# A two-layer decoder on one core: the second self-attention rewritten with its scores made twice, so that exponentials come out already turned

**Profiler page.** The page is one execution under the profiler, slowest core; times in us unless marked ns, Lnnn a source line. Parts: engine busy times, 40 slices in busy tenths (PEclk is TensorE's granted clock), DMA queues, the critical chain, the costliest instruction groups (busy, mean ns, idle before and its releaser), DMA issues. The chain is left out here.

```text
span 1163.5 us, 17812 instructions
## 1 busy us (share of the span) xinstructions
PE 981.9 (84%) x5380; PEld 753.3 (65%) x5380; DVE 842.9 (72%) x1761; ACT 776.2 (67%) x2013; POOL 364.5 (31%) x484
## 2 busy tenths in 40 slices
PE   6899998565998258888637999999999996499997
PEld 3566665554886145555425888888888885278886
DVE  6899998764668458888895777777777775646665
ACT  5999999163664269999535767666776664256664
POOL 5300000411776210000243332232223223067774
PEclk9655555678997679999867999999999997699999
DMA  9000000001420462220000000000000000054442
GB/s 352 13 1 1 1 1 1 1 1 58 160 82 1 73 91 30 25 27 0 0 1 0 1 1 2 1 2 1 2 1 1 1 1 1 8 165 132 127 130 65
DMA packets 33452, 45.35 MB, mean 39 GB/s; under 512 B 6187, under 2 KB 20063, under 8 KB 32991
## 3 DMA queue, kind: packets, MB, share of 16 engines
q1 hardware_dynamic: 33375, 44.41, 14.6%
HBM read 40.46 MB, written 3.93 MB: 38 GB/s over the span
## 5 line engine op out<-in xcount | busy, mean ns | idle before, releaser
L1602 POOL TENSOR_SCALAR e_probs<-e_probs,e_inverse 128x589 f32<-128x589 f32 x128 | 97.4, 761 | 244.8 <-DVE e_inverse L1767 244.8
L554 ACT ACTIVATE banks<-banks,a_minus_max 128x512 f32<-128x512 f32 x256 | 171.1, 1277 | 4.3 <-DVE a_minus_max L442 4.3
L442 DVE TENSOR_REDUCE a_minus_max<-banks 128x2 f32<-128x1024 f32 x128 | 156.2, 1224 | 18.6 <-PE banks L466 8.0
L554 ACT ACTIVATION_READ_ACCUMULATOR banks<-banks,a_minus_max 128x1 f32 x256 | 152.2, 824 | 0.0
L1710 ACT ACTIVATE e_probs<-e_probs,e_minus_max 128x589 f32<-128x589 f32 x128 | 101.3, 792 | 38.4 <-DVE e_probs L1776 38.4
L1400 ACT ACTIVATE dh_probs<-banks,dh_minus_max 128x256 f32<-128x256 f32 x256 | 117.8, 476 | 5.3 <-DVE dh_minus_max L1366 4.5
L1776 DVE TENSOR_SCALAR_CACHE_REDUCE e_probs<-banks,l1b_row_shift 128x589 f32<-128x589 f32 x128 | 105.7, 826 | 10.8 <-PE banks L1610 10.1
L1786 DVE TENSOR_TENSOR e_turned_low<-banks,e_turned_high 128x512 fp32r<-128x512 f32 x128 | 87.9, 687 | 31.1 <-ACT e_turned_high L1720 31.1
L1720 ACT CAST e_turned_high<-banks 128x512 fp32r<-128x512 f32 x128 | 74.8, 584 | 48.8 <-PE banks L1642 48.7
L1366 DVE TENSOR_REDUCE dh_minus_max<-banks 128x1024 f32 (+1 forms) x64 | 78.1, 1222 | 39.2 <-PE banks L1292 37.6
L466 PE MATMUL banks<-a_k_high,a_head_high 32*128 32x512 f32 x256 | 98.4, 770 | 4.8 <-ACT banks L554 2.5
(11 more groups left out here) (350 smaller groups left out, 2613.2 us busy)
## 6 DMA issues: line engine op xcount, KB each, us to landing
f_route_wide<-route_scratch SPq DMA_DIRECT2D x128, 128.0 KB, 3.0
c_route_wide<-route_scratch SPq DMA_DIRECT2D x64, 128.0 KB, 3.0
k_w_f<-in_w SPq DMA_DIRECT2D x1, 3280.0 KB, 20.5
d_q_stack<-split_scratch SPq DMA_DIRECT2D x24, 128.0 KB
k_w_de<-in_w SPq DMA_DIRECT2D x1, 2048.0 KB, 13.2
l_w_abc<-in_w SPq DMA_DIRECT2D x1, 1736.0 KB, 7.7
split_scratch<-d_split_parts SPq DMA_DIRECT2D x4, 384.0 KB, 6.3
d_k_stack<-split_scratch SPq DMA_DIRECT2D x24, 64.0 KB
```

What stands on the lines that cost most here:

```text
L442: dve.tensor_reduce(minus_max[:, i, :], k.ps[:, 2 * slot:2 * slot + 2, :], AX_X, ALU.max, negate=True).then_inc(sem["max_ready"], 1)
L554: last = act.activation(k.ps[:, 2 * slot + side, :], k.ps[:, 2 * slot + side, :], ACT.Exp, bias=minus_max[:, i, side:side + 1], accum_out= ...
L1602: pool.tensor_scalar(at, at, inverse[:, s % 4:s % 4 + 1], 1.0, ALU.mult, ALU.mult).then_inc(sem["normed"], 1)
```

**Timings so far.**

| | us |
| --- | --- |
| median of three runs | 1168.84 (1165.63 to 1170.30) |
| the profiled execution's own time | 1165.32 |
| its span in the trace | 1163.5 |

**Computes.**

```python
def _L1_attn_ref(x, q_w, q_b, k_w, k_b, v_w, v_b, conv_w, conv_b, out_w, out_b):
    q = x @ q_w.T + q_b
    xd = lax.conv_general_dilated(transpose(x), conv_w, window_strides=(2,), padding=[(1, 1)],
                                  feature_group_count=128) + conv_b        # depthwise, 3 taps: 256 keys
    k = xd @ k_w.T + k_b
    v = xd @ v_w.T + v_b
    # split into 16 heads of 8 channels
    att = softmax(einsum('bhnd,bhmd->bhnm', q, k) / sqrt(8), axis=-1)
    out = einsum('bhnm,bhmd->bhnd', att, v)
    return out @ out_w.T + out_b

x = x + _L0_attn_ref(_layernorm(x), ...)      # layer 0: attention, cross-attention, experts
x = x + _L0_xattn_ref(_layernorm(x), ...)
x = x + _L0_ffn_ref(_layernorm(x), ...)
x = x + _L1_attn_ref(_layernorm(x), ...)      # the part that changes
x = x + _L1_xattn_ref(ctx, _layernorm(x), ...)
x = x + _L1_ffn_ref(_layernorm(x), ...)
```

**Patch.** Both functions become one, `attn1`. The convolution's outer taps are folded into the weights of k and v, so TensorE adds three products in PSUM. q and k are split into two float32r parts instead of three bf16 ones, and go through DRAM into stacks of 24 rows (three products of parts) a head, four heads to the 128 partitions at rows 0, 32, 64 and 96.

The scores of every head are made twice. A first time, with queries on the partitions, they go into three single banks, and VectorE takes only the maxima from them. The negated maxima of eight heads (a "half" of a batch) are turned by TensorE, copied by ScalarE, and stored by eight DMAs into row 24 of the query stacks, against a row of ones in the key stacks. A second time, with keys on the partitions and 25 rows, the scores come out turned and with the maximum subtracted, into two slots of two banks each. ScalarE takes the exponential of 1024 columns at once, without bias and without sum, straight into the operand of the product with v. The transposes of the probabilities and the copies of the turned ones are gone. v has a column of ones for each head, so the product gives the denominators too; a product with `d_spread` spreads them over the rows, VectorE takes the reciprocal of 128 x 512, and GpSimd multiplies. The main loop has 64 steps (one step is one head's work); the second scores lag the first by 12 steps. The folding of the cross-attention's weights moves from the start of the stage into the loop's first steps. The next stage loses its inversion, spreading, transposes and multiplication, and its output projection takes two products where it took one.

```diff
...
+        TERMS, ROWS, MAX_ROW = 3, 25, 24
+        Q_PARTS, K_PARTS = (0, 1, 0), (0, 0, 1)
+        STEPS, HALVES, LAG, E_RING = 16 * B, 2 * B, 12, 6
+        S_BANKS, T_SLOTS, T_FIRST, SUMMED = 3, 2, 3, 7
...
+        tap_w = m.sb("tap_w", [P, 4, D])
...
+        q_stack, k_stack = m.sb("q_stack", [P, B, 4, S], F32R), m.sb("k_stack", [P, B, 4, NK], F32R)
+        v_wide = m.sb("v_wide", [P, B, NK // P, H, 32])
+        e = m.sb("e", [P, E_RING, 2, S])
...
+        minus_max = m.sb("minus_max", [P, HALVES, QT, 8])
...
+        inverse = m.sb("inverse", [P, 2, S])
...
+        def t_step(w):
+            return w // 16, w // 4 % 4, w // 2 % 2, 2 * (w % 2)
+        s_use, n_use, t_use, m_use = {}, {}, {}, {}
+        for x in range(STEPS + LAG):
+            w = x - LAG
+            if x < STEPS:
+                s_use[x] = 2 * len(s_use) + len(n_use)
+            if x % 8 == 1 and 9 <= x < 9 + 8 * HALVES:
+                m_use[x // 8 - 1] = len(t_use) + len(m_use)
+            if 0 <= w < STEPS:
+                t_use[w] = len(t_use) + len(m_use)
+            if w % 8 == 4 and w >= 12:
+                n_use[w // 8 - 1] = 2 * len(s_use) + len(n_use)
+        n_use[HALVES - 1] = 2 * len(s_use) + len(n_use)
+        def s_bank(use):
+            return use % S_BANKS
+        def t_bank(use):
+            return T_FIRST + 2 * (use % T_SLOTS)
...
+            def store(b):
+                for ready, i, parts, width in (("q_low", 0, q_parts, S), ("k_low", 1, k_parts, NK)):
+                    sp.wait_ge(sem[ready], b + 1)
+                    for c in range(2):
+                        sp.dma_start(k.scratch[i, b, c, :, 0:width], parts[:, b, c, :].bitcast(F32)).then_inc(stored[b], 16)
+            def load(b, i):
+                sp.wait_ge(stored[b], 64)
+                for s, (stack, parts, width) in enumerate(((stack_words[0], Q_PARTS, S), (stack_words[1], K_PARTS, NK))):
+                    for j in range(4):
+                        for term in range(TERMS):
+                            rows = slice(32 * j + HD * term, 32 * j + HD * term + HD)
+                            src = k.scratch[s, b, parts[term], :, 0:width].rearrange("(g j d) t -> j d g t", g=4, j=4)
+                            sp.dma_start(stack[rows, b, 2 * i:2 * i + 2, :],
+                                         src[j, :, 2 * i:2 * i + 2, :]).then_inc(loaded[b][i], 16)
+            def load_maxima(hf):
+                b, i = hf // 2, hf % 2
+                sp.wait_ge(sem["t_taken"], m_use[hf] + 1)
+                for head in range(8):
+                    row_at, g = 32 * (head // 2) + MAX_ROW, 2 * i + head % 2
+                    sp.dma_start(stack_words[0][row_at:row_at + 1, b, g, :],
+                                 max_rows[head:head + 1, i, :].bitcast(F32)).then_inc(sem["max_loaded"], 16)
...
+            for b in range(2):
+                store(b)
+                load(b, 0)
+                load(b, 1)
+            load_maxima(0)
+            store(2)
+            store(3)
+            load(2, 0)
+            load_maxima(1)
+            load(2, 1)
+            load_maxima(2)
+            load(3, 0)
+            load_maxima(3)
+            load(3, 1)
+            for hf in range(4, HALVES):
+                load_maxima(hf)
...
+            for hf in range(HALVES):
+                out = k.attended[:, hf % 2, hf // 2, :]
+                pool.wait_ge(sem["s_taken"], n_use[hf] + 1)
+                pool.tensor_tensor(out, out, inverse[:, hf % 2, :], ALU.mult).then_inc(sem["inverted"], 1)
...
+            def maximum(x):
+                pair, use = x // 2, s_use[x]
+                hf, at = pair // 4, 4 * (pair % 2) + pair // 2 % 2
+                for s in range(2):
+                    dve.wait_ge(sem["s_filled"], use + s + 1)
+                    out = minus_max[:, hf, 2 * (x % 2):2 * (x % 2) + 2, at + 2 * s]
+                    src = k.ps[:, s_bank(use + s), :].rearrange("p (q t) -> p q t", t=NK)
+                    dve.tensor_reduce(out, src, AX_X, ALU.max, negate=True).then_inc(sem["s_taken"], 1)
+            def invert(hf):
+                use = n_use[hf]
+                dve.wait_ge(sem["s_filled"], use + 1)
+                if hf >= 2:
+                    dve.wait_ge(sem["inverted"], hf - 1)
+                dve.reciprocal(inverse[:, hf % 2, :], k.ps[:, s_bank(use), :]).then_inc(sem["s_taken"], 1)
...
+            for x in range(STEPS + LAG):
+                if x < STEPS:
+                    maximum(x)
+                w = x - LAG
+                if w % 8 == 4 and w >= 12:
+                    invert(w // 8 - 1)
+            invert(HALVES - 1)
...
+            def project(b):
...
+                    pe.wait_ge(sem["q_low"], b)
+                pe.matmul(k.ps[:, 5, :], weight(k, "d_q"), x_padded[:, b, 1:S + 1], start=True,
+                          stop=True).then_inc(sem["q_done"], 1)
...
+                before, after = x_padded[:, b, 0:S:2], x_padded[:, b, 2:S + 1:2]
+                pe.matmul(k.ps[:, 6, 0:NK], tap_w[:, 0, :], before, start=True, stop=False)
+                pe.matmul(k.ps[:, 6, 0:NK], tap_w[:, 1, :], after, start=False, stop=False)
+                pe.wait_ge(sem["conv_ready"], b + 1)
+                pe.matmul(k.ps[:, 6, 0:NK], weight(k, "d_k"), conv[:, b, :], start=False, stop=True)
...
+            def scores(x):
+                pair, use = x // 2, s_use[x]
+                b, g, first = pair // 8, pair // 2 % 4, 2 * (pair % 2)
+                if x % 8 == 0:
+                    pe.wait_ge(loaded[b][g // 2], LOADED)
+                for s in range(2):
+                    if use + s >= S_BANKS:
+                        pe.wait_ge(sem["s_taken"], use + s - S_BANKS + 1)
+                    rows = slice(32 * (first + s), 32 * (first + s) + HD * TERMS)
+                    for i in range(2):
+                        q = 2 * (x % 2) + i
+                        last = pe.matmul(k.ps[:, s_bank(use + s), i * NK:(i + 1) * NK],
+                                         q_stack[rows, b, g, q * P:(q + 1) * P], k_stack[rows, b, g, :],
+                                         start=True, stop=True)
+                    last.then_inc(sem["s_filled"], 1)
+            def turn_maxima(hf):
+                use = m_use[hf]
+                pe.wait_ge(sem["s_taken"], s_use[8 * hf + 7] + 2)
+                if use >= T_SLOTS:
+                    pe.wait_ge(sem["t_taken"], use - T_SLOTS + 1)
+                for q in range(QT):
+                    last = pe.transpose(k.ps[0:8, t_bank(use), q * P:(q + 1) * P], minus_max[:, hf, q, :], k.ident[:, :])
+                last.then_inc(sem["t_filled"], 1)
+            def turned_scores(w):
+                b, g, t, first = t_step(w)
+                if w == 0:
+                    pe.wait_ge(sem["ones_loaded"], 64)
+                if w % 8 == 0:
+                    pe.wait_ge(sem["max_loaded"], 128 * (w // 8 + 1))
+                use = t_use[w]
+                if use >= T_SLOTS:
+                    pe.wait_ge(sem["t_taken"], use - T_SLOTS + 1)
+                for s in range(2):
+                    rows = slice(32 * (first + s), 32 * (first + s) + ROWS)
+                    last = pe.matmul(k.ps[:, t_bank(use) + s, :], k_stack[rows, b, g, t * P:(t + 1) * P],
+                                     q_stack[rows, b, g, :], start=True, stop=True)
+                last.then_inc(sem["t_filled"], 1)
+            def attend(w):
+                b, g, t, _ = t_step(w)
+                pe.wait_ge(sem["t_taken"], t_use[w + 1] + 1)
+                if w == 0:
+                    pe.wait_ge(sem["v_ones"], 4)
+                    pe.wait_ge(sem["v_taken"], B)
+                if w % 8 == 0 and w:
+                    pe.wait_ge(sem["att_copied"], w // 8)
+                for j in range(4):
+                    last = pe.matmul(k.ps[32 * j:32 * j + 32, SUMMED, :], v_wide[:, b, t, 4 * g + j, :],
+                                     e[:, (w + j // 2) % E_RING, j % 2, :], start=(w % 8 == 0), stop=(w % 8 == 6))
+                last.then_inc(sem["attended"], 1)
+            def denominators(hf):
+                use = n_use[hf]
+                pe.wait_ge(sem["att_copied"], hf + 1)
+                pe.wait_ge(sem["s_taken"], use - S_BANKS + 1)
+                pe.matmul(k.ps[:, s_bank(use), :], weight(k, "d_spread"), k.attended[:, hf % 2, hf // 2, :], start=True,
+                          stop=True).then_inc(sem["s_filled"], 1)
...
+            for b in range(B):
+                turn(b)
+                project(b)
+            pe.wait_ge(sem["v_taken"], B)
...
+            for x in range(STEPS + LAG):
+                w = x - LAG
+                if x < STEPS:
+                    scores(x)
+                if x < 4:
+                    fold(x)
+                if x == 4:
+                    fold_biases()
+                if x % 8 == 1 and 9 <= x < 9 + 8 * HALVES:
+                    if x == 9:
+                        pe.wait_ge(sem["fold_taken"], 6)
```

(159 more changed lines are left out.)

390 lines of the change are left out of this document (98 added, 292 removed).

**Predicted.** VectorE was to bound the loop at 2.05 us a step; 52 such steps (107 us), 12 trailing (18) and a normalisation (6) end the attention 24 us earlier, the next stage saves about 8 us: 1138 us, range 1108 to 1172.

**Outcome.** Change in run time: +0.95%.

| | median us | range us | ratio to the kernel before (95% interval) |
| --- | --- | --- | --- |
| before (7 runs) | 1168.13 | 1165.63 to 1170.30 | |
| changed (7 runs) | 1178.11 | 1173.34 to 1185.40 | 1.0095 (1.0064 to 1.0126) |

The change made the kernel about 10 us slower. First the page's span and TensorE line of the changed kernel.

A forecast was written before the change was run, and what follows sets the result against it.

The forecast's parts named there:

- the price of TensorE's work: In the new loop: two makings of the scores 0.9 us, products with v 0.3 to 0.5 us a step.
- the 546 us forecast: End of the attention: 52 steps at 2.05 us, 12 trailing at 1.5 us, a last normalisation of 6 us; 24 us earlier.
- That ScalarE is relieved: In the heads' loop, one exponential of 1024 columns should cost about 1.05 us, by the 0.59 us of a 512-column copy.
- That VectorE needs 1.8 us a step: In the loop: maxima as two halves about 1.4 us a step, plus a 3.5 us reciprocal every eight steps.
- That it thereby becomes the limit: In the loop, VectorE sets the pace: 2.05 us a step including the maxima's travel.
- That TensorE runs at 1.2 GHz: In the loop, TensorE expected at 1.2 GHz, as in the first attention, whose scores use 32 rows too.
- The scores' price, 0.22 us per matmul: In the loop, from the first attention's 92 matmuls of 512 columns in 20 us; two makings of the scores 0.9 us.
- About 2 us per eight steps for the maxima's way: In the loop, about 2 us more per eight steps while the maxima travel by eight DMAs.
- First exponentials near 415 us: At the loop's start, 96 stack DMAs, over 30 us, queue before the first maxima; exponentials begin 12 steps into the maxima.
- About 8 us less in the next stage: After the attention, the next stage loses its inversion, spreading and transposes, saving about 8 us.
- The rival that the forecast named for a slower kernel: In the loop, one row group's matmuls do not overlap: scores 1.8 us, TensorE 2.7 us a step, about 1185 us; slower 0.14.

**Why the prediction was wrong.**

The forecast was 1138 us, range 1108 to 1172; the kernel takes 1178.11 us, 0.95% more than before.

The main cause: in the new loop TensorE is the limit, because its scores are matmuls on 24 or 25 rows and the clock granted to it beside them is 1.2 GHz for most of the loop. At that clock a step takes 2.41 us, no less than the 2.35 us of a head before, when ScalarE was the limit, so making ScalarE's work shorter brought nothing. Three runs show it. With the same number of matmuls and columns contracted over all 128 rows the granted clock went from 0.50 to 0.59 up to 1.00, the step from 2.41 to 2.05 us, and the kernel from 1178 to 1151.86 us. With four transposes more in each step the clock stayed at 0.50 and the step grew by 1.25 us (1274.18 us). With the products with v in bf16, which shortens only TensorE's work, the kernel took 1157.48 us. A fourth run decides less: with VectorE's reciprocal replaced by a copy, 2.7 us less work per eight steps, the kernel took 1176.49 us, no measurable difference, but a wait of TensorE for DMAs grew in its place.

The step of the forecast that failed is the price of TensorE's work, 1.2 to 1.4 us a step. Measured are 2.3 us a step in a plain pair of steps, and 2.7 us a step with what comes once in eight. So not VectorE's 1.8 us set the pace, with 2 us per eight steps for the maxima's way, 2.05 us in all, but TensorE.

In the profiled run, the slowest of seven, the attention ended at 594.1 us instead of the 546 us forecast. Of these 48 us, 28 lie in the loop (153.1 us of exponentials instead of 125), 18 in the start (433.2 instead of 415 us) and 2 in the end. Against the kernel before the loop is only 2.6 us longer: it explains why nothing was gained, and the later start is the largest part of what was lost.

The steps one by one:

- That ScalarE is relieved (1.05 us for an exponential of 1024 columns): right, 1.02 us.
- That VectorE needs 1.8 us a step: right, 2 x 0.681 + 3.357 / 8 = 1.78 us. That it thereby becomes the limit: wrong. Its maxima waited 33.7 us for TensorE between 440 and 560 us.
- That TensorE runs at 1.2 GHz: right. Its price was mis-sized: 0.9 us a step for the two makings of the scores and 0.3 to 0.5 us for the products were forecast. Measured on a pair of steps in the trace: 2.7 us for the scores (0.35 us of it a wait) and 1.9 us for the products, 1.35 + 0.95 = 2.3 us a step. The products had been priced below even their time at the full clock: before, 224 of them, four a head, took 29.8 us, 0.53 us a head. The scores' price, 0.22 us per matmul, came from the first attention, where matmuls of 512 columns alternate between two row groups (strips of 32 rows). Here two matmuls of 256 columns on the same rows follow each other, each with a weight load of its own (295 ns at this clock); that this made them dearer is likely, but no run separates it. What comes once in eight steps, the spreading of the denominators, the turning of the maxima and a wait for the reciprocal, had no term for TensorE; it took 3.4 us, 0.4 us a step.
- About 2 us per eight steps for the maxima's way: TensorE's waits for these DMAs were 2.0 us in 120 us of the changed kernel, most of their way being hidden behind its own work. They are there as soon as something else becomes shorter: 14.3 us with the reciprocal a copy, 11.3 us with bf16.
- First exponentials near 415 us: they came at 433.2 us in the profiled run. The folding of weights, now in the first steps, ran mostly at the 0.50 clock there (395 to 412 us), and the first exponential waits for the stores of batches 2 and 3 behind the first maxima. With the reciprocal a copy, which changes nothing ahead of the loop, they came at 427.3 us, with the folding at clock 1.00 up to 400 us; this may be a part of the spread from 1173 to 1185 us, which no run separated.
- About 8 us less in the next stage: nearly right, 47 instead of 54 us from the attention's last instruction to the first scores of the cross-attention.

Added up for the profiled run, to the first scores of the cross-attention: 16.6 us later start, 2.6 us longer row of exponentials (153.1 against 150.5 us), 3.5 us longer tail, 6.6 us less in the next stage, together 16 us (641.5 against 625.4 us). Its span is 20 us longer; the other 4 us lie behind that point, in code that the change leaves alone (542.1 against 538.1 us, and 536.6 to 542.1 us among the profiled runs), and no run says why. The median is 10 us slower; its execution has no trace here, and an earlier start would fit.

The rival that the forecast named for a slower kernel was TensorE at 2.7 us a step and 1185 us, with 14%. Its limit and its step came: 2.73 us in the middle of the loop. That the number fits so well is in part luck, for it had the scores at 1.8 us a step (1.35 measured) and the products at 0.3 to 0.5 us (0.95 measured), two errors that nearly cancel. The first attention's row, TensorE busy 20.00 of 20 us at 0.50 with 32-row scores, showed the clock beforehand; it could not show a matmul's price, since ScalarE was busy 20.00 of 20 us in it too.

What the start is worth by itself stays open. Moving the stores ahead brought the first exponential to 424.4 us and no measurable time; moving the folding and the maxima as well made a new wait of 11.3 us and 1187.97 us. Open too is whether the few rows themselves or the running of two heads side by side keeps the clock low, since the run over all 128 rows takes away both.

On the clock, the Trainium skill's page "TensorE: Matmul & The Clock Gate" (section "What's actually happening") names two levels of TensorE, 1.2 and 2.4 GHz. The traces agree: the same product of 512 columns with v takes 1061 ns where the granted clock is 0.50 and took 605 ns in the kernel before, where it was 1.00.

**What to carry to other kernels.**

When matmuls move from many rows to a quarter of them, price every matmul of that loop at 1.2 GHz as well, also those that were not changed, and add them up, with what comes only once in several steps, before naming another engine the limit. A matmul that uses all 128 rows can be the cheaper one: here it lost the side-by-side pair and still saved 0.36 us a step. The run that shows this had values of four heads in the rows; whether rows of zeros do the same has to be measured. Where several waits take turns in one group of steps, removing one shows the next, so a run that takes one away and finds nothing does not show that it is free.

**What was not expected of the hardware.**

A busy TensorE did not get the fast clock: with 24-row scores and 128-row transposes it was busy 20.00 of 20 us at 0.50, window after window, while with 128-row scores it was busy 17.87 of 20 us at 1.00. In the loop of the changed kernel the clock rose for a few microseconds during or just after the products over full rows and columns that spread the denominators (0.67 to 0.84 in such stretches of 5 us), as here:

```profile
505.00:510.00 5.00, 2.95 (x20) 1.71 (x22) 5.00 (x5) 1.75 (x3) 1.27 (x1) 0.79 0.02 2
```

It fell again while TensorE waited for the reciprocal (about 508 us) or in the work that followed (about 532 us, after another of them). With the products with v in bf16 the same spreading products seldom raised it (0.50 in all but two of the stretches of 5 us from 440 to 540 us), so such a product does not always raise it, and what else does stays open.
